# A decoder block on one core: attention by pairs of batches with 32-row strips and folded weights, and the last pair's cosine on VectorE

## What was changed

The groups become two heads of two batches, whose queries, keys and values lie in one strip of 32 partitions; cosine and dot products contract over that strip alone, with the odd and the even head's queries selected by a mask of two rows of copies. The mixing puts the values on the stationary side, four heads into four strips of output partitions, and its result is turned back. The centring of the norms, the gain g1, Wo, W1 times Wm and Wqo times W2 are folded into weights that TensorE multiplies together early, and the squares for two norms are summed by ScalarE. The stages of all pairs follow each other by 4 slots, one stage a slot, 12 stages. The residual goes to the output rows in memory, and the experts' outputs are added to it by the scatter. The last pair's cosine polynomial runs as a Horner chain on VectorE. The diff, cut:

```diff
-ROW = 2 * D + 2
+ROW = D + 2
...
         def group(k):
-            return G[:, k // 2, HG * (k % 2):HG * (k % 2) + HG, :].rearrange("p n s -> p (n s)")
+            return Gf[:, k * 512:(k + 1) * 512]
+        def head(b, n):
+            at0 = (HG * (b // 2) + n // 2) * 512 + (b % 2) * 256 + (n % 2) * 128
+            return Gf[:, at0:at0 + S]
...
-        STAGE_SLOTS = [[8, 10, 11, 13, 14, 15, 17, 18, 19, 20, 21, 22, 23],
-                       [12, 13, 13, 15, 16, 17, 18, 19, 21, 22, 23, 24, 25],
-                       [14, 15, 16, 19, 20, 21, 22, 23, 24, 25, 27, 28, 29],
-                       [18, 19, 20, 22, 23, 24, 25, 26, 27, 28, 29, 30, 31]]
-        NSLOTS = max(GROUPS + 4, 1 + max(when[-1] for when in STAGE_SLOTS))
-        AT = [[(stage, pair) for pair in range(NPAIR) for stage, at_slot in enumerate(STAGE_SLOTS[pair]) if at_slot == k]
-              for k in range(NSLOTS)]
-        NORM_OF_STAGE = {0: 1, 4: 2, 5: 3, 9: 4}
+        NSTAGES = 12
+        NSLOTS = HG * (NPAIR - 1) + 6 + NSTAGES
+        AT = [[(k - HG * pair - 6, pair) for pair in range(NPAIR) if 0 <= k - HG * pair - 6 < NSTAGES] for k in range(NSLOTS)]
+        NORM_OF_STAGE = {1: 1, 4: 2, 5: 3, 8: 4}
...
-                sp.dma_start(xd[:, e:e + 4, 0:D + 2],
-                             toks[e * CAP:(e + 4) * CAP, 0:D + 2].rearrange("(e c) r -> c e r", e=4)).then_inc(s[f"back{e // 4}"], 16)
-            for h, back in enumerate(("back_res0", "back_res1")):
-                es = slice(h * NE // 2, (h + 1) * NE // 2)
-                sp.dma_start(xd[:, es, D + 2:ROW],
-                             toks[es.start * CAP:es.stop * CAP, D + 2:ROW].rearrange("(e c) r -> c e r", c=CAP)).then_inc(s[back], 16)
+                sp.dma_start(xd[:, e:e + 4, :],
+                             toks[e * CAP:(e + 4) * CAP, :].rearrange("(e c) r -> c e r", e=4)).then_inc(s[f"back{e // 4}"], 16)
...
+            def rsqrt_of_sum(i, p):
+                pb = batches(p)
+                pool.wait_ge(s[f"s{i}_sb"], PAIR * (p + 1))
+                g.tensor_tensor(rstd[:, i, pb], acc[:, i - 1, pb], mhalf[:, 0:PAIR], ALU.pow).then_inc(s["rstd_done"], 1)
...
+                if p == NPAIR - 1:
+                    link(ones_row)
+                    pool.wait_ge(s["th_sb"], p + 1)
+                    g.tensor_tensor(qe, th, sig[:, pb].unsqueeze(2).broadcast_to([128, PAIR, NQ]), ALU.mult).then_inc(s["ths_sb"], 1)
+                    return
...
-            pool.wait_ge(s["hT_sb"], 2 * NHALF)
-            for n in range(NH):
-                g.tensor_scalar(cosm[1][:, :, n, :], qh[:, HALF:B, :], hm[:, 1, n:n + 1], 1.0,
-                                ALU.mult, ALU.mult).then_inc(s["cosm1"], 1)
-            pool.wait_ge(s["cos_ps"], GROUPS // NHALF)
-            for n in range(NH):
-                g.tensor_scalar(dotm[1][:, :, n, :], qT[:, HALF:B, :], hm[:, 0, n:n + 1], 1.0,
-                                ALU.mult, ALU.mult).then_inc(s["dotm1"], 1)
-            pool.wait_ge(s["l_rows"], 16 * 5)
+            for h in range(NHALF):
+                hb = slice(h * HALF, (h + 1) * HALF)
+                for j in range(2):
+                    g.tensor_scalar(qTm[:, j, hb, :], qT[:, hb, :], evod[:, j:j + 1], 1.0,
+                                    ALU.mult, ALU.mult).then_inc(s["qsel"], 1)
...
-                                     eo[:, e, :], None, bounds_check=TOK - 1, oob_is_err=False).then_inc(s["routed"], 16)
+                                     eo[:, e, :], None, bounds_check=TOK - 1, oob_is_err=False,
+                                     compute_op=ALU.add).then_inc(s["routed"], 16)
...
+            def square_sums(i, p, src):
+                for n in range(PAIR):
+                    b = p * PAIR + n
+                    a.activation(junk[:, n, :], src[:, n, 0:RA], ACT.Square, accum_out=acc[:, i, b:b + 1]).then_inc(s[f"s{i + 1}_sb"], 1)
...
+            def gain(k):
                 dve.wait_ge(s["sin_sb"], k + 1)
+                v.scalar_tensor_tensor(group(k), group(k), 10.0, ps[k % 4][:], ALU.add, ALU.mult).then_inc(s["cos_g"], 1)
...
+            for k in range(HG, GROUPS):
+                gain(k)
+            for k in range(HG, 2 * HG):
+                maximum(k)
...
+            def last_cosine(p):
+                pb = batches(p)
+                qm, _, u, z, acc7, ths = (ffs[:, i, pb, :] for i in range(6))
+                dve.wait_ge(s["qm_sb"], p + 1)
+                link(v.tensor_scalar(u, qm, ROUND, None, ALU.add))
+                link(v.scalar_tensor_tensor(u, u, ROUND, qm, ALU.subtract, ALU.subtract))
+                link(v.scalar_tensor_tensor(z, u, 4.0, u, ALU.mult, ALU.mult))
+                link(v.tensor_scalar(z, z, 1.0, None, ALU.min))
+                link(v.tensor_scalar(acc7, z, COS[7], None, ALU.mult))
+                for c in range(6, 0, -1):
+                    link(v.scalar_tensor_tensor(acc7, acc7, COS[c], z, ALU.add, ALU.mult))
+                dve.wait_ge(s["ths_sb"], 1)
+                v.scalar_tensor_tensor(qe9[:, pb, 0:NQ], acc7, COS[0], ths, ALU.add, ALU.mult).then_inc(s["qe_sb"], 1)
...
-                if j == 0:
-                    dve.wait_ge(s["y_sb"], PAIR * (p + 1))
-                    means = stats(1, y1, p)
...
+                    if p == NPAIR - 1:
+                        last_cosine(p)
+                if j == 4:
+                    dve.wait_ge(s["s2_sb"], PAIR * (p + 1))
+                    v.tensor_tensor(y1[:, pb, :], gained(p)[:, :, 0:D], g2r[:].unsqueeze(1).broadcast_to([128, PAIR, D]),
+                                    ALU.mult).then_inc(s["t_sb"], 1)
+                if j == 5:
...
+            def cosine(bank, k, bb):
+                pr, j = divmod(k, HG)
+                b = PAIR * pr + bb
+                return t.matmul(half_bank(bank, bb), kh[strip(j), b, :], qhm[strip(j), :, b, :], start=True, stop=True)
...
-            keep_warm(5, 14)
...
+                for k in (k0, k0 + 1):
+                    j = k % HG
+                    pair = ps[k % 4][:].rearrange("p (b n s) -> p b n s", b=PAIR, n=2)
+                    for par in range(2):
+                        t.matmul(pair[:, :, par, :], negsel[strip(j), par, :], mTb[strip(j), pb, :],
+                                 start=(par == 0), stop=False, skip_group_check=True)
+                for bb in range(PAIR):
+                    for k in (k0, k0 + 1):
+                        j, b = k % HG, PAIR * (k // HG) + bb
+                        last = t.matmul(half_bank(k % 4, bb), kT[strip(j), b, :], qTm[strip(j), :, b, :],
+                                        start=False, stop=(bb == 1), skip_group_check=True)
+                        if bb:
+                            last.then_inc(s["dot_ps"], 1)
...
-                for i in range(HG):
-                    n = HG * gi + i
-                    last = t.matmul(ps[2 + b % 2][:, n * 32:n * 32 + HD + 1], G[:, b, n, :], va[:, b, n, :], start=True, stop=True)
...
+                for bb in range(PAIR):
+                    for c in range(4):
+                        n = 4 * i + c
+                        last = t.matmul(ps[U_BANK][strip(c), (2 * bb + i) * 128:(2 * bb + i + 1) * 128], va[:, PAIR * p + bb, n, :],
+                                        head(PAIR * p + bb, n), start=True, stop=True)
+                if i:
+                    last.then_inc(s["u_ps"], 1)
...
+                    t.matmul(ps[Y_BANK][:, 0:PAIR * RIN], ones1[:], biasY.rearrange("p b c -> p (b c)"),
+                             start=True, stop=False, skip_group_check=True)
+                    t.matmul(ps[PAIR_BANK[p]][:, 0:PAIR * RA], ones1[:], biasA.rearrange("p b c -> p (b c)"),
+                             start=True, stop=False, skip_group_check=True)
+                    for n, b in enumerate(bs):
+                        t.matmul(yq[:, n, :], tT[:, b, :], rin[:, 0:RIN], start=False, stop=False, skip_group_check=True)
+                        t.matmul(gained(p)[:, n, 0:D], tT[:, b, :], rin[:, RIN:RIN + D], start=False, stop=False, skip_group_check=True)
```

More of the change, by code:

```diff
@@ L701, in _ @@
-            dve.wait_ge(s["hT_sb"], 1)
-            for n in range(NH):
-                v.tensor_scalar(cosm[0][:, :, n, :], qh[:, 0:HALF, :], hm[:, 1, n:n + 1], None,
-                                ALU.mult).then_inc(s["cosm0"], 1)
-            for k in range(GROUPS):
+                unit_keys(h)
+            after(norms)
+            for j in range(2):
+                last = v.tensor_reduce(least[:, j:j + 1], nrm[:, :, 8 * j:8 * j + 8], XY, ALU.min)
+            last.then_inc(s["least_sb"], 1)
@@ L828, in stage @@
-                    last.then_inc(s["xn3_sb"], 1)
-                if j == 7:
+                    for b in bs:
+                        ins = v.scalar_tensor_tensor(xs[:, b, :], y1[:, b, :], rstd[:, 2, b:b + 1], xs[:, b, :], ALU.mult, ALU.add)
+                        if b < bs[-1]:
+                            x2.append(mark(ins))
+                        else:
```

(136 more changed lines are left out.)

734 lines of the change are left out of this document (342 added, 392 removed).

## The computation

```python
# attention block (h = _layernorm(x)); Q, K, V per head, 8 heads of 16
qq = einsum(Q, Wc2q) + bc2q;  kq = einsum(K, Wc2q) + bc2q
fid = (qq . kq) / max(|qq| |kq|, 1e-8)
aw = 0.5 * fid * (1 + 0.1 * sin(pi * fid)) + 0.5 * (Q . K) / 4
attn = (softmax(aw) @ V) @ Wo + bo
x1 = LN(h + attn, g1, beta1)
qm = (x1 @ W1 + b1) @ Wm + bm
qe = tanh(qm) * cos(qm * pi / 4)
x = x + LN(x1 + (qe @ Wqo + bqo) @ W2 + b2, g2, beta2)
# cross attention: one head over ctx, masked
n = _layernorm(x);  lg = where(mask < -1, mask, n @ ctx.T / sqrt(128))
x = x + softmax(lg) @ ctx
# mixture of 16 experts, top 1, capacity 80, tokens in order
n = _layernorm(x);  p = softmax(n @ gate_w.T);  e = argmax
x = x + p[e] * (gelu(n @ w1[e]) @ w2[e])   # 0 for tokens past the capacity
```

## The kernel as it stood

| | us |
|---|---|
| time, median of 3 (range) | 205.45 (203.28 to 205.91) |
| the profiled execution: its own time / its span | 205.69 / 203.9 |
| TensorE, VectorE, ScalarE, GpSimd busy in the span | 159.0, 111.6, 69.5, 89.7 |
| first cosine matmul of the first loop, by the chain of waits | 32.89 |
| last pair's cosine polynomial on GpSimd, by the chain of waits | 128.32 to 133.59 |
| first token scatter of the last pair | 158.04 |

### One profiled run, no edit

How to read it: one execution, slowest core, us unless ns; L and a number is a source line. 1 busy time by engine, 2 the same in 40 slices (tenths; PEclk the granted TensorE clock), 3 DMA queues, 4 the chain that set the end, 5 groups by cost and what they waited for, 6 DMA issues and landing times.

```text
span 203.9 us, 2872 instructions
## 1 busy us (share of the span) xinstructions
PE 159.0 (78%) x899; PEld 115.8 (57%) x899; DVE 111.6 (55%) x396; ACT 69.5 (34%) x175; POOL 89.7 (44%) x204
## 2 busy tenths in 40 slices
PE   0689499999768999999799475564555949999970
PEld 0575396445323566566476354463335939999960
DVE  1699992887775344454439848979775000222220
ACT  2123272685227553333312242333425022222210
POOL 4673429029970000012764682856533300355562
PEclk9999859999979999999957955557555795999997
DMA  5648999998000000000000000000112192000000
GB/s 90 139 110 218 343 346 334 311 325 241 0 3 6 0 0 0 3 0 2 0 0 0 3 0 26 2 26 28 60 45 68 49 213 32 7 19 17 20 18 13
DMA packets 18933, 15.88 MB, mean 78 GB/s; under 512 B 5405, under 2 KB 14150, under 8 KB 18916
## 3 DMA queue, kind: packets, MB, share of 16 engines
q1 hardware_dynamic: 17444, 14.30, 25.2%
q0 software_dynamic: 896, 1.35, 2.1%
q10 hardware_dynamic: 576, 0.04, 0.2%
HBM read 12.49 MB, written 3.56 MB: 79 GB/s over the span
## 4 chain that ended last, share of the span: by engine, by line
PE 53%; DVE 19%; POOL 11%; DMA 5%; issue 5%; ACT 3%; SPq 1%; DVEq 0%; POOLq 0%; ACTq 0%
PE bank L1018 8%; PE bank L1231 7%; PE bank L1217 7%; PE bank L1103 6%; PE bank L1087 5%; PE bank L928 3%; POOL rstd L349 2%; DMA G<-slot_tokens 2%; PE bank L998 2%; DMA xs<-in_x 2%; PE bank L934 2%; PE bank L1089 2%; DVE bns L623 2%; PE bank L959 2%; DVE w2f L731 1%
## 5 line engine op out<-in xcount | busy, mean ns | idle before, releaser
L437 POOL DMA_INDIRECT out<-md,G x16 | 14.6, 911 | 25.4 <-DVE md L917 18.7
L917 DVE SCALAR_TENSOR_TENSOR md<-bank,G 80x128 f32<-80x128 f32 x16 | 5.5, 347 | 35.1 <-PE bank L1231 35.1
L1231 PE MATMUL bank<-w2s,G 128*80 128x128 f32 x128 | 24.0, 281 | 0.0
L1217 PE MATMUL bank<-G,w1s 128*128 128x80 f32 x128 | 23.7, 284 | 0.0
L1217 PEld LDWEIGHTS bank<-G,w1s 128*128 128x128 f32 x128 | 21.3, 218 | 0.0
L767 DVE SCALAR_TENSOR_TENSOR G<-G,bank 128x512 f32<-128x512 f32 x16 | 11.0, 687 | 16.7 <-PE bank L1089 16.7
L581 ACT ACTIVATE G<-G 128x512 f32<-128x512 f32 x16 | 10.1, 630 | 27.3 <-DVE G L767 27.3
L1018 PE MATMUL bank<-md,kh 128*128 128x512 f32 x32 | 19.0, 679 | 0.0
L1103 PEld LDWEIGHTS bank<-va,G 128*128 128x128 f32 x128 | 16.4, 201 | 4.0 <-issue 3.6
L1103 PE MATMUL bank<-va,G 128*128 128x17 f32 x128 | 17.9, 273 | 0.1
L1087 PE MATMUL bank<-md,kT 128*128 128x512 f32 x32 | 17.9, 644 | 0.0
(11 more groups left out here) (220 smaller groups left out, 333.8 us busy)
## 6 DMA issues: line engine op xcount, KB each, us to landing
w1s<-in_L_ffn_w SPq DMA_DIRECT2D x4, 1024.0 KB, 12.2
slot_tokens<-blank SPq DMA_DIRECT2D x1, 1290.0 KB, 12.6
G<-slot_tokens SPq DMA_DIRECT2D x4, 162.5 KB, 3.7
G<-slot_tokens SPq DMA_DIRECT2D x2, 320.0 KB, 6.1
xs<-in_x SPq DMA_DIRECT2D x2, 256.0 KB, 3.9
G<-in_L_attn_W SPq DMA_DIRECT2D x2, 256.0 KB
cx<-in_ctx SPq DMA_DIRECT2D x1, 512.0 KB, 4.1
mk<-in_mask_BxSxS_fk SPq DMA_DIRECT2D x1, 512.0 KB, 5.5
```

Source lines behind the costliest of these rows:

```text
L437: g.indirect_dma_start(rows, bass.IndirectOffsetOnAxis(ap=xd[:, e, D + 1:D + 2].bitcast(U32), axis=0), eo[:, e, :], None, bounds_check=TOK ...
L1217: last = t.matmul(ps[5 + e % 3][:, c * CAP:(c + 1) * CAP], w1s[:, e, c * 128:(c + 1) * 128], xdT[:, e * CAP:(e + 1) * CAP], start=True, st ...
L1231: last = t.matmul(ps[EO_BANK[e % 3]][0:CAP, 0:128], hT[:, e % 3, c, :], w2s[:, e, c, :], start=(c == 0), stop=(c == 3))
```

## Measured

Slower: a run takes 9.7% more time than it did.

The changed kernel takes 224.1 us (222.96 to 229.2), the kernel before 205.53 us beside it: a ratio of 1.0968, 95% interval 1.0898 to 1.1038, so slower. The profiled execution of the changed kernel took 229.4 us (span 227.7) and is one of its longer ones, some 5 us above the median.

A forecast was written before the change was run, and what follows sets the result against it. It took VectorE to bound the loops once strips overlap, and stage latency the tail: loops to 85, tail 38 to 123, plus 46 is 169 of span; measured about 2 above, less about 3 for the gather, 168 us, range 156 to 182.

The forecast's parts named there:

- If different strips overlap, TensorE stops being the limit: Loops: with overlapping 32-row strips VectorE becomes the limit, 48 passes over 512 columns at about 687 ns, 33.0 us.
- its opposite case: Whole kernel: strips do not overlap and TensorE, waiting more often, runs at the lower clock; ends near 214 us.
- The 32 and 128 instructions: Loops before the change: fp32 matmuls ascribed to one group, 32 of 679 ns for cosines, 128 of 273 ns for mixing.
- Loops ending near 85, 19 us saved: Loops: half the VectorE passes and the folding end near 51, the second half's sixteen slots near 85, against 104.
- The start at 30 us: Ahead of the loops: groups were expected to start at about 30 us.
- A tail of 38 us: Last pairs' stages: 54 us falls to 38 through fewer stages and a shorter last-pair chain, reaching 123 us.
- the 16 us of savings: Tail: the expected fall from 54 to 38 us; the strongest way to the other side has the tail return it.
- The last pair's chain on VectorE: Tail: twelve short VectorE steps replace the last pair's 5 us chain on GpSimd.
- The end: From send to end: 46 us remain, experts' matmuls untouched; scatter gives about 1 us back, gather should lose about 3.
- Strongest way to the other side: Whole kernel: no strip overlap, lower TensorE clock already in the attention, ending near 214 us; slower was given 0.02.
- Its terms (15, 10 and 16 on top of 168): Slower case: mixing with 128 columns instead of 17 adds some 15 us, the lower clock 10, the tail returns 16.

## Review

### Why the prediction was wrong

The main cause of the slower time that the runs isolate is TensorE's wait, in its own order, behind GpSimd's cosine polynomials, about 5 us each: about half of the 20 us lost. In the new schedule every pair's transpose of the activations follows one slot after the polynomial is started, and TensorE, which takes its work in order, waited 11.2 us for it where it had waited 3.1. With the polynomials of three pairs left out, the changed kernel took 210.4 us instead of 224.1, the kernel before 202.1 instead of 205.5, so they cost the one 6.1% and the other 1.6%: 9 us more, by the intervals 3.5 to 15. With the polynomials on VectorE the changed kernel took 215.8. The old kernel, with only that transpose moved up to the slot after, took 222.3; this shows the mechanism, but 6.7 of its 16.1 us of waits are the last pair's, whose polynomial the change moved to VectorE. The distance of the slots is not the whole of it: with one slot put between again, the changed kernel took 224.7 us. TensorE's wait fell to 3.1 us there, but the next pair's first products, which need a bank that the transposed activations still hold, took its place on the chain of waits.

The other half is TensorE's work in the second loop, which did not get shorter in time: with the three polynomials left out of both kernels, TensorE was busy for 43.2 us of 48 at a granted clock of 0.68 in the changed one and for 42.4 of 44 at 0.99 in the old one, and that loop took 46.5 us and 39.9. The polynomials explain the smaller part of the 56 us between the forecast of 168 and the measured 224.1; the changed kernel without them was still at 210.4. Of the 59 us by which the traced span (227.7) lies above the forecast's 169, 41 are the loops, 14 the tail (up to the last pair's first send) and 3 the end.

- **"If different strips overlap, TensorE stops being the limit": half right.** They overlap. The first 16 cosine instructions of 256 columns took 2.04 us at a granted clock of 0.50. In the kernel before two instructions of 512 columns took 0.86 us at 1.00, which makes some 0.43 us for 256 columns at half clock and 6.9 us for sixteen, an estimate: an overlap of about 3.4. The Trainium skill, "TensorE: Matmul & The Clock Gate", section "Measured speedup vs the span model", has 3.07 times for four 32-row tiles of 512 columns; the trace of these first 16 agrees roughly, with 3.4. The later rounds of sixteen took 3.3 to 3.8 us, about 2 by the same estimate, where each group also waits in the program for a bank that VectorE frees; the dots, given two strips at a time, took 1.71 us for eight, about 2 as well. And TensorE stayed the limit: from 60 to 92 us it was busy for 29.24 of 32 us at a clock of 0.50, VectorE for 12.57. With the same matmuls widened to the whole array the clock was 1.00 and the time 225.9 us: the overlap and the lower clock weigh each other up. The prediction had the lower clock, but only in its opposite case and only together with strips that do not overlap. The 32 and 128 instructions that it gave to one group are those of all sixteen.
- **Loops ending near 85, 19 us saved: the step that failed first and most.** The last exponential started at 126.2. The step gave the second half 34 us (51 to 85), by VectorE's passes with the first pairs' stages beside them, and left out what TensorE newly does: products with the folded weights, bias rows of one partition, a centring of the context, together 24.1 us of busy time (about 5 of them in the tail) against 20.8 saved in cosines, dots and mixing. From the first to the last exponential it took 58.7 us, and 46.5 without the polynomials. The start at 30 us was mis-sized too: the first cosines began at 39.9 (37.9 with all polynomials on VectorE), behind folding products (TensorE busy 9.70 of the 10 us from 30 on, at 0.50) and a slower VectorE (below).
- **A tail of 38 us: wrong.** From the last exponential to the last send it took 53.7 us, where the kernel before took 49.2. The step counted stages that fell away and the last pair's polynomial, and did not ask where the other pairs' polynomials stand in TensorE's order: the third pair's wait of 4.1 us falls into the tail. But without the three polynomials the tail was still 49.4 us, against 47.7 in the old kernel without them: the 16 us of savings did not come. In the changed kernel's trace 3.9 us of its chain of waits (144.18 to 148.03, at a clock of 0.50) are the new bias rows and folded products of the last pair; where the rest went stays open.
- **The last pair's chain on VectorE: right.** 2.5 us (154.32 to 156.80) in place of 5.1 for a GpSimd chain (95.80 to 100.92). It was the one pair that was spared; moving the other three as well gave 8.3 us more.
- **The end: mis-sized.** The gather was 0.9 us shorter (3.64 for 4.55) where 3 were expected. The accumulating scatter, from which 1 us was expected back, cost time: its issue takes 1403 ns for 908, GpSimd falls behind at the last experts, and from the end of the last expert's matmuls to the end of the span it is 9.5 us (218.2 to 227.7) instead of 6.4 (197.5 to 203.9). No row stood behind the 3 and the 1.
- **"Strongest way to the other side", 214 us:** it named the clock, the tail and the mixing, not the order behind the polynomials, and so missed by 10 us the time that came. Its terms (15, 10 and 16 on top of 168) add up to 209, not 214, and its condition did not hold: the strips did overlap, and mixing took 7.3 us of busy time for 17.9 where it was to add 15. That it came near is in part luck.

What stays open: how much of the other half is the clock and how much the added products was not separated, nor how much of the polynomials' cost is the distance of the slots and how much the shared bank, and the plain scatter was not tried by itself.

### What to carry to other kernels

When a schedule by slots is made regular, look for the longest chain on a side engine and count the slots between its start and the instruction of an in-order engine that needs it; one slot too few can cost that wait for every round and for all that stands behind it (205.5 us became 222.3 in the old kernel). Look also at what else links the rounds, such as a shared bank: putting the slot back into the changed kernel gave nothing. Leave the chain's work out once in both versions: what each gains says how much was hidden. Matmuls on strips can show an engine that is always busy and a clock that stays at half, so price them with both, and count the products that a folding adds.

### What was not expected of the hardware

From 40 to 92 us, with strips of 32 rows, TensorE was busy for 46.8 of 52 us and the granted clock stayed at 0.50. In the kernel with all polynomials on VectorE the clock was 1.00 from 36 to 40 us, where the first strips start (37.9), and 0.50 from 44 to 88, while they ran; idle 128x128 matmuls ahead of them lifted it for some 10 us (0.93 from 44 to 56), and it fell again. The same instructions on the whole array ran at 1.00 from 60 to 112.

VectorE ran slower beside GpSimd. In the changed kernel GpSimd works on while VectorE normalises the queries and keys (VectorE first, then GpSimd, start, us):

```profile
26.27 0.66 DVE L735 SCALAR_TENSOR_TENSOR G<-G 128x128 f32<-128x128 f32 x1
26.96 4.04 DVE L739 TENSOR_TENSOR md<-md,G 128x256 f32<-128x256 f32 x4
```

```profile
24.69 2.80 POOL L427 TENSOR_SCALAR md<-qT,evod 128x512 f32<-128x512 f32 x4
27.46 2.51 POOL L433 TENSOR_TENSOR xs<-xs,be2r 128x1024 f32<-128x1024 f32 x1
```

In the kernel before, with GpSimd idle at that point, the same two take:

```profile
24.10 0.29 DVE L683 SCALAR_TENSOR_TENSOR G<-G 128x128 f32<-128x128 f32 x1
24.42 1.43 DVE L687 TENSOR_TENSOR md<-md,G 128x256 f32<-128x256 f32 x4
```

One of the four products of L739 lasted 2.57 us, about as long as GpSimd's 2.51 us addition. In the kernel before the step L683 itself took 0.66 us at 22.75, with GpSimd busy until 23.28, and 0.29 at 24.10, with GpSimd idle. The Trainium skill, "SBUF — State Buffer", section "SBUF: two separate sides", says that VectorE instructions with two SBUF inputs and GpSimd instructions that read SBUF share a port pair that one of them holds for its whole instruction; the traces agree. No run moved the GpSimd work away by itself.
